# Attention residual added in PSUM by TensorE through the identity

**Profile.** How to read it: one execution, slowest core, us unless ns; L and a number is a source line. 1 busy time by engine, 2 the same in 40 slices (tenths; PEclk the granted TensorE clock), 3 DMA queues, 4 the chain that set the end, 5 groups by cost and what they waited for, 6 DMA issues and landing times.

```text
span 51.7 us, 1021 instructions
## 1 busy us (share of the span) xinstructions
PE 40.9 (79%) x310; PEld 26.3 (51%) x312; DVE 40.2 (78%) x135; ACT 28.6 (55%) x63; POOL 23.5 (45%) x64
## 2 busy tenths in 40 slices
PE   0999899999996859649957996999994596996700
PEld 0332789685442645429824682599482352842500
DVE  2799778848983599999889999989999954699520
ACT  3600656395476768967998079339649900056020
POOL 4789432099999989736950031040029204016000
PEclk9999995569999999999999999999999999999999
DMA  0392400000000000000000000000000000002002
GB/s 0 80 304 42 35 5 0 0 0 0 0 0 6 0 0 0 0 6 13 6 0 0 0 0 0 0 13 0 0 0 0 0 0 0 0 0 101 1 0 101
DMA packets 1565, 0.92 MB, mean 18 GB/s; under 512 B 404, under 2 KB 1560, under 8 KB 1560
## 3 DMA queue, kind: packets, MB, share of 16 engines
q1 hardware_dynamic: 1104, 0.79, 4.9%
q10 hardware_dynamic: 456, 0.08, 1.7%
HBM read 0.60 MB, written 0.26 MB: 17 GB/s over the span
## 4 chain that ended last, share of the span: by engine, by line
PE 35%; DVE 24%; POOL 13%; ACT 10%; issue 7%; DMA 6%; POOLq 0%; DVEq 0%
PE ps L1013 8%; ACT probs L511 8%; DMA x_sb<-in_x_dram 6%; PE ps L994 5%; PE ps L963 4%; POOL stacks L303 4%; DVE negmax L761 4%; POOL stacks L304 4%; PE ps L996 4%; PE ps L935 3%; PE ps L1029 3%; PE ps L859 2%; POOL parts L310 2%; PE ps L913 2%; POOL wc L298 2%
## 5 line engine op out<-in xcount | busy, mean ns | idle before, releaser
L761 DVE TENSOR_REDUCE negmax<-ps 128x2 f32<-128x512 f32 x16 | 10.7, 675 | 0.8 <-PE ps L963 0.6
L511 ACT ACTIVATE probs<-ps 128x1024 f32<-128x1024 f32 x8 | 8.0, 1021 | 3.9 <-PE ps L996 3.9
L833 PE MATMUL ps<-warm 128*128 128x512 bf16 x28 | 8.9, 452 | 1.4 <-DVE warm L556 1.3
L994 PE MATMUL ps<-stacks 128*128 128x256 f16 x32 | 7.0, 273 | 0.0
L352 POOL TENSOR_TENSOR on<-pvq,rsum 128x256 f32<-128x256 f32 x3 | 1.8, 616 | 10.7 <-DVE rsum L683 10.7
L996 PE MATMUL ps<-qmk,ident 128*128 128x256 f16 (+1 forms) x32 | 6.6, 246 | 0.0
L963 PE MATMUL ps<-stacks 128*128 128x256 f16 x32 | 6.0, 274 | 0.2 <-ACT stacks L485 0.2
L833 PEld LDWEIGHTS ps<-warm 128*128 128x128 bf16 x30 | 3.2, 113 | 5.0 <-issue 2.2
L1013 PE MATMUL ps<-probs,v_aug 128*32 128x256 f32 x64 | 4.3, 384 | 1.7 <-ACT probs L511 1.5
L913 PE MATMUL ps<-wT,xtT 128*128 128x384 f32 x8 | 3.2, 505 | 0.7 <-ACT xtT L437 0.6
L994 PEld LDWEIGHTS ps<-stacks 128*128 128x128 f16 x32 | 3.1, 98 | 0.8 <-ACT stacks L492 0.4
(11 more groups left out here) (159 smaller groups left out, 94.4 us busy)
## 6 DMA issues: line engine op xcount, KB each, us to landing
x_sb<-in_x_dram SPq DMA_DIRECT2D x1, 256.0 KB, 2.9
out_dram<-y_sb SPq DMA_DIRECT2D x2, 128.0 KB, 1.7
wqkv_sb<-in_L_attn_w_qkv_dram SPq DMA_DIRECT2D x1, 192.0 KB, 3.0
wout_sb<-in_L_attn_w_out_dram SPq DMA_DIRECT2D x1, 64.0 KB, 3.3
bout_bc<-in_L_attn_b_out_dram ACTq DMA_DIRECT2D x1, 64.0 KB, 3.8
params<-in_L_conv_ln_w_dram ACTq DMA_DIRECT2D x1, 1.0 KB
params<-in_L_conv_ln_b_dram ACTq DMA_DIRECT2D x1, 1.0 KB
params<-in_L_conv_dt_w_dram ACTq DMA_DIRECT2D x1, 0.5 KB
```

The costliest lines, as they stand in the source:

```text
L511: act.activation(probs[:, 2 * c:2 * c + 2, :, :].rearrange("p h k q -> p (h k q)"), s2_ps[c % 2].rearrange("p a n -> p (a n)"), ACT.Exp, s ...
L761: dve.tensor_reduce(negmax[:, g, :, quadrant], s1_ps[h % 2].rearrange("p (q k) -> p q k", q=HALVES), AX_X, ALU.max, negate=True).then_inc( ...
L833: pe.matmul(ps[:, bank, :], warm[:, 0:P], warm[:], start=True, stop=True)
L994: pe.matmul(dst, kT[:, e, HW * b + P * t:HW * b + P * (t + 1)], qT[:, e, HW * b:HW * (b + 1)], start=True, stop=False)
```

**Starting point.**

- median of 3 timed runs: 53.62 us (53.51 to 53.62)
- the profiled execution: 53.42 us
- its span, first to last instruction: 51.7 us
- PE busy: 40.9 us, 79% of the span
- DVE busy: 40.2 us, 78%
- ACT busy: 28.6 us, 55%
- POOL busy: 23.5 us, 45%
- chain that ended last: PE 35%, DVE 24%, POOL 13%, ACT 10%, DMA 6%

**Computes.**

```python
def _ln_t(v, eps=1e-05):
    m = jnp.mean(v, axis=-1, keepdims=True)
    s = jnp.var(v, axis=-1, keepdims=True)
    return (v - m) / jnp.sqrt(s + eps)

x = x + _L0_conv_ref(_gn(x), ...)
t = _to_tokens(x)                       # 2 x 256 tokens x 128 channels
t = t + _L1_attn_ref(_ln_t(t), w_qkv, w_out, b_out)   # 8 heads of 16
t = t + _L1_ffn_ref(_ln_t(t))           # tests channels > 0.5, shifts integers,
x = _from_tokens(t, x)                  # adds 2.0 at one-hot channels 32..51
```

**Patch.** The residual is no longer added by VectorE. TensorE adds it: for each token tile a matmul with the identity as weights and `t1b` as the moving operand opens the accumulation (`start=True`), and both groups of the projection accumulate on it. `t2` and its semaphore are gone. The statistics, the centring and ScalarE's `t3` read the projection's PSUM tile. The centring becomes one instruction for each tile, with the tile's mean as a scalar per partition. Since ScalarE now reads a PSUM bank which VectorE reads too, `plus_normalised` also waits for `s_above`, VectorE's channel test. The PSUM tiles of element 1 lie in banks 1 and 6 instead of 0 and 1, and its first projection waits for VectorE's read of bank 6 (`s_pvq`).

```diff
@@ tiles and PSUM
-        t2 = sb("t2", [P, NT, C])
...
-        proj_ps = [ps[:, 0, 0:HW].rearrange("p (t c) -> p t c", c=C), ps[:, 0:2, HW:HW + C]]
+        proj_ps = [ps[:, 0, 0:HW].rearrange("p (t c) -> p t c", c=C), ps[:, 1:7:5, HW:HW + C]]
@@ ScalarE
             def plus_normalised(b):
                 act.wait_ge(s_nfm, b + 1)
+                act.wait_ge(s_above, b + 1)
                 for t in tiles(b):
-                    act.activation(t3[:, t, :], t2[:, t, :], ACT.Identity, bias=neg_fm[:, t:t + 1],
+                    act.activation(t3[:, t, :], proj_ps[b][:, t % HALVES, :], ACT.Identity, bias=neg_fm[:, t:t + 1],
                                    scale=one_frs[:, t:t + 1]).then_inc(s_t3, 1)
@@ VectorE
-            def residual(b):
-
-                if b == 1:
+            def token_stats(b):
+                if b == 0:
+                    dve.wait_ge(s_proj, 1)
+                    link(*[dve.bn_stats(fst[:, t, :], proj_ps[0][:, t, :]) for t in tiles(b)])
+                else:
                     for t in tiles(1):
                         dve.wait_ge(s_proj, t)
-                        dve.wait_ge(s_t1b, t + 1)
-                        dve.tensor_tensor(t2[:, t, :], proj_ps[1][:, t - HALVES, :], t1b[:, t, :], ALU.add)\
-                           .then_inc(s_t2, 1)
-                        dve.wait_ge(s_t2, t)
-                        dve.bn_stats(fst[:, t, :], t2[:, t, :]).then_inc(s_fst, 1)
-                    return
-                dve.wait_ge(s_proj, b + 1)
-                dve.wait_ge(s_t1b, 2 * b + 2)
-                dve.tensor_tensor(t2[:, 2 * b:2 * b + 2, :], proj_ps[b],
-                                  t1b[:, 2 * b:2 * b + 2, :], ALU.add).then_inc(s_t2, 1)
-
-            def token_stats(b):
-                dve.wait_ge(s_t2, b + 1)
-                if b == 0:
-                    link(*[dve.bn_stats(fst[:, t, :], t2[:, t, :]) for t in tiles(b)])
+                        dve.bn_stats(fst[:, t, :], proj_ps[1][:, t - HALVES, :]).then_inc(s_fst, 1)
...
-                link(dve.tensor_tensor(centred[:, ts, :], t2[:, ts, 0:SHR + 1],
-                                       fmv[:, ts, 0].unsqueeze(2).broadcast_to([P, HALVES, SHR + 1]), ALU.subtract),
+                link(*[dve.tensor_scalar(centred[:, t, :], proj_ps[b][:, t % HALVES, 0:SHR + 1], fmv[:, t, 0:1], None,
+                                         ALU.subtract) for t in tiles(b)],
@@ VectorE's list
             largest(15)
-            residual(0)
             odd_shifts(3)
             token_stats(0)
...
             one_hots(0)
-            residual(1)
             token_stats(1)
@@ TensorE
+            def add_residual(b, t):
+                pe.wait_ge(s_t1b, 2 * b + t + 1)
+                pe.matmul(proj_ps[b][:, t, :], ident[:], t1b[:, 2 * b + t, :], start=True, stop=False,
+                          skip_group_check=True)
+
+            def project(b, t, g):
+                pe.wait_ge(s_oT, 2 * b + g + 1)
+                return pe.matmul(proj_ps[b][:, t, :], oT[:, 2 * b + g, P * t:P * (t + 1)], woutT[:, g, :],
+                                 start=False, stop=(g == 1), skip_group_check=True)
+
+            def project_first():
+                pe.wait_ge(s_max, B * HEADS - 1)
+                for t in range(HALVES):
+                    add_residual(0, t)
+                    for g in range(2):
+                        last = project(0, t, g)
+                last.then_inc(s_proj, 1)
+
+            def project_last(g):
+                pe.wait_ge(s_max, B * HEADS)
+                pe.wait_ge(s_pvq, NG - 1)
+                for t in range(HALVES):
+                    if g == 0:
+                        add_residual(1, t)
+                    last = project(1, t, g)
+                    if g == 1:
                         last.then_inc(s_proj, 1)
@@ TensorE's list
-            project(0)
+            project_first()
             shift_rows(3)
...
-            project(1, [0])
+            project_last(0)
             keep_warm(WARM_PV, 2)
-            project(1, [1])
+            project_last(1)
             output(0)
```

More of the change, by code:

```diff
@@ L212, in conv_attn_ffn @@
         s_wpad, s_wo, s_woT = sem("wout_padded"), sem("woutT_done"), sem("woutT_ready")
-        s_proj, s_t2 = sem("proj_done"), sem("t2_ready")
+        s_proj = sem("proj_done")
         s_nfm, s_eqz = sem("t3_coefs"), sem("one_hots_zeroed")
@@ L1017, in values @@
                     last.then_inc(s_pv, 1)
[L1019 to L1031, removed]
+            def add_residual(b, t):
[21 more added lines that the diff above has]
+                    if g == 1:
                         last.then_inc(s_proj, 1)
-                if b == 0:
-                    last.then_inc(s_proj, 1)
             def output(b):
```

**Estimate beforehand.** TensorE, then ScalarE, TensorE again and finally VectorE were taken to set the pace; +0.23 - 0.62 + 0.19 = -0.20 us from 53.62 gave a predicted median of 53.42 us, range 53.2 to 53.8 without the slower rival.

**Effect.** Faster: a run takes 0.6% less time than it did.

| | before | after |
|---|---|---|
| median of 22 timed runs each | 53.49 us | 54.28 us |
| lowest of them | 53.16 us | 53.05 us |
| ratio after to before | | 0.994 [0.9914, 0.9965] |
| the profiled execution | 53.42 us | 53.28 us |
| its span | 51.7 us | 51.6 us |

The ratio counts undisturbed executions alone: of the kernel before 18 of 22 (up to 53.67 us), of the changed kernel the 5 of 22 between 53.05 and 53.28 us, while the other 17 lie at 53.89 us and above, which is why the median over all runs points the other way. So there are two things to explain: 0.3 us gained (forecast: 0.20), and some 0.8 us that most executions of the changed kernel pay. The interval of the ratio, -0.46 to -0.19 us, just holds the forecast as well; the rows of the traces tell the two apart.

What follows compares the result with a forecast made beforehand.

Steps and rivals of the forecast that it cites:

- What a matmul through the identity costs: TensorE: each added identity matmul is two passes, 0.22 us; two in each projection add 0.45 us of TensorE there.
- The third term from PSUM: ScalarE's L505 also waits for the channel test; claimed 0, as the test comes 0.43 us earlier and VectorE stays last.
- What bounds the kernel, and where the change acts: TensorE, ScalarE, then VectorE set the pace; the change acts at TensorE's 35.40 us and VectorE's 44.38 us.
- First projection, +0.23: Four more TensorE passes, 0.45 us, make the value matmuls L1013 start 0.23 us later, at 36.84.
- Both covers: Before the value matmuls: transposes' wait for VectorE's shift parts (0.14 us), and the matmuls' wait for an exponential.
- Rival A: First projection: covers fail and the whole 0.45 us reaches the path; +0.02 us in all, 53.64 us; chance 0.13.
- Last projection, 0: Four passes before the warming matmuls, 0.45 us, hide in TensorE's 0.57 us wait for VectorE's tile, leaving 0.12 us.
- Statistics, -0.62: Last two tiles on VectorE: without the additions, the second tile's statistics start at 44.60 instead of 45.22 us.
- rival B: Small surcharge of 0.055 us per VectorE read of PSUM, in statistics and centring; -0.03 us in all, 53.59; chance 0.17.
- C: Slower rival: PSUM reads hold VectorE far longer in last statistics and centring; +0.29 us in all, 53.91; chance 0.14.
- Centring, +0.19: VectorE near the end: two 41-element steps from PSUM at 0.175 us each cost 0.35 us instead of 0.16.
- sum: Whole path: +0.23 for the first projection, -0.62 for the statistics, +0.19 for the centring, giving -0.20 us.

Runs made afterwards that it cites:

- the front alone: Element 0 as in the changed kernel, element 1 as in the kernel before but in the banks of the change; ratio 1.0042 [1.0012, 1.0071] to the kernel before.
- the shortened kernel: The changed kernel with four warming multiplies fewer, 697 TensorE instructions; 52.91, 53.04, 53.07 and 53.24 us.

**Why the prediction was right or wrong, point by point.**

Two steps failed. "What a matmul through the identity costs" priced the added matmuls by their passes on TensorE alone and put the longer instruction list at nothing; where this list fetches a third packet it costs 0.8 to 1.0 us, and the median over all runs, 54.28 us, lies above the range for it. And "The third term from PSUM" took all that follows the centring to move in step with it; VectorE's `active` gave 0.10 us more, so that the path is shorter by 0.31 us and not by 0.20. The point by point account:

- **What bounds the kernel, and where the change acts:** right for the path. The chain of after runs through the same two places.
- **First projection, +0.23:** right, +0.22 by the trace and +0.22 by the front alone (1.0042). Both covers worked as read: no wait ahead of the transposes, the values at 36.83 against 36.84 forecast. Rival A is out.
- **Last projection, 0:** right in outcome; the cover left over was 0.21 us, not 0.12, mostly because the wait also lengthens the passes behind it (0.07 us).
- **Statistics, -0.62:** right to the hundredth (44.98 - 0.38 = 44.60 us for the second tile). Reading PSUM cost 0.30 us against 0.29 from SBUF. Of the 0.055 us of rival B, let alone the 0.11 of C, nothing is seen. Nor is the estimate of 0.065 us each seen that the prediction made from the Trainium skill's figures (VectorE: DVE Perf Modes, "The TRN2 errata — SBUF-src ops pay a fixed extra latency per instruction").
- **Centring, +0.19:** right (0.175 us a step; 0.44 earlier at `raised` against 0.43 forecast).
- **Third term, "VectorE stays last":** the conclusion right, but the prediction stopped following VectorE at the centring. It treated everything behind it as moving in step, and one row did not: `active` lost 0.10 us because GpSimd's `hot` lay only on its first 0.08 us now. At that place GpSimd gained 0.59 us (47.25 - (47.04 - 0.38)) and VectorE 0.44, so the two queues shifted against each other. This term is missing from the **sum**: -0.31 in place of -0.20.
- **The base:** the forecast was counted from 53.62, the median of three runs; over 22 runs it was 53.49. With it and -0.31 the sum gives 53.18, which lies within the 53.05 to 53.28 of the executions behind the ratio. The range's lower end of 53.2 was made from the bounds of the front and the centring, not from anything behind them, and so was too high; but from 53.62 the -0.31 would still have given 53.31, so that it was the base that took these executions out at the lower end.
- **What none of the cases held:** the change adds 16 instructions to TensorE's list (eight passes and their weight loads), and where the list so fetches a third packet at the end this costs 0.8 to 0.9 us (inside the output transfer) or 0.96 (behind the span). By their times that is most executions of after; one of them was traced. The prediction priced them by their time on TensorE and by nothing else; its one case on the slower side, dear reads of PSUM, was the wrong one. In a median over all runs this step outweighs all others.

**To carry to other kernels.**

When a change moves one engine's steps, follow every later step of it to the end and set each beside what other engines run at that time; a two-element step can change by 0.1 us because its neighbour moved. Count instructions as well as time: where a list grows, look at the instruction queue's packets in the profile, and look for one near the end of the execution, where it has nothing to hide behind. And an instruction split in two can cost twice: two steps with a scalar per partition took 0.175 + 0.175 us for what one with the mean broadcast did in 0.16.

**What the runs showed of the hardware.**

A 16 KB instruction packet took 0.9 to 1.4 us of a DMA engine's time. In the middle of the kernel (two in every trace) no row read here shows a cost; at the end it cost 0.8 to 0.9 us inside the output transfer or about 1 us behind the span. Where TensorE's list had 689 to 699 instructions in the trace no profiled execution had the third packet; with 705 to 707 one of three traces of after has it (that of 54.97 us, not those of 53.23 and 53.28), and so has the kernel lengthened by eight multiplies; with 713 all three traces have it. That the other long executions of after hold it too is inferred from their times and from the shortened kernel. The Trainium skill (Runtime: NRT & Kernel Launch, "Instruction fetch mechanics") describes blocks of 16 KiB, 256 instructions, and calls the cost of crossing from one to the next mostly hidden. The size agrees with the 16 KB of the packets here; that the cost is hidden agrees with the first two, as far as the rows read here show, and not with the last one (0.8 to 1.0 us). Why the changed kernel escapes it in 5 of 22 executions stays open.
